# Order of two waits, and the place of the prefix scan, in a two-recurrence kernel on eight cores

### What is the reference?

```python
def _derivative(q, p, drive, coupling, bias):        # oscillator, four times a step
    i_couple = jnp.tanh(q) @ coupling.T
    dq = q - q ** 3 / 3.0 - p + drive + i_couple + bias
    dp = EPSILON * (q + ALPHA - BETA * p)
    return (dq, dp)
...
def cell(h, x):                                      # GRU, once a step
    gi = x @ W_ih + b_ih
    gh = h @ W_hh + b_hh
    ...
    r = jax.nn.sigmoid(i_r + h_r)
    z = jax.nn.sigmoid(i_z + h_z)
    n = jnp.tanh(i_n + r * h_n)
    h_new = (1.0 - z) * n + z * h
...
x = x + attn(...)                                    # layer 0
x = x + ffn(oscillator(cond, x))
x = x + attn(gru(cond, x))                           # layer 1
x = x + ffn(conv(x))
```

### Which lines change?

TensorE waits for the tanh ahead of q; in the first stage of a step VectorE's state waits for the field ahead of the sum, as in the other stages. In the second to fourth stage of a step the scan is issued ahead of the rest if no wide operation stands in the slot; otherwise, and in the first stage, it stays behind it. The cell's reset comes behind the rest and ahead of a scan that stays behind, and ahead of `third`. `in_slots`' `issue` and `tiles_at` now return whether they issued anything.

```diff
     def issue(slot):
+        found = ahead[0] <= slot
         while ahead[0] <= slot:
...
+        return found
...
+                pe.wait_ge(tanh_ready, 4 * t + i + 1)
                 if t or i:
                     pe.wait_ge(q_ready, 4 * t + i)
-                pe.wait_ge(tanh_ready, 4 * t + i + 1)
...
             def state(t, i):
 
-                if i == 0:
-                    dve.wait_ge(sum_ready, 4 * t + i + 1)
                 dve.wait_ge(field_ready, 4 * t + i + 1)
-                if i > 0:
-                    dve.wait_ge(sum_ready, 4 * t + i + 1)
+                dve.wait_ge(sum_ready, 4 * t + i + 1)
...
                 if i == 0:
                     hidden_rest(t)
-                elif i == 2:
-                    reset(t)
                 elif i == 3:
                     difference(t)
...
-                    beside(4 * now + i)
+                    wide = beside(4 * now + i)
                     if now < S:
                         if 4 * now + i < 2 * FLOAT8_SLOTS:
+                            wide = True
                             float8_weights(4 * now + i)
                         elif now >= LAST_FROM and (4 * now + i) % (4 * TILE) in WEIGHT_SLOTS:
+                            wide = True
                             last_weights(len(WEIGHT_SLOTS) * (now // TILE - LAST_FROM // TILE)
                                          + WEIGHT_SLOTS.index((4 * now + i) % (4 * TILE)))
-                    tiles_at(now, i, EARLY)
+                    wide = tiles_at(now, i, EARLY) or wide
                     if t >= 0:
                         before(t, i)
                     if now < S:
+                        if i > 0 and not wide:
+                            polynomials(now, i)
                         tanh_rest(now, i)
-                        polynomials(now, i)
+                    if t >= 0 and i == 2:
+                        reset(t)
+                    if now < S:
+                        if i == 0 or wide:
+                            polynomials(now, i)
                         if i == 2:
                             third(now)
```

More of the change, by code:

```diff
@@ L1889, in tiles_at @@
             def tiles_at(now, i, jobs):
+                found = False
                 for tile in range(TILES):
@@ L1894, in tiles_at @@
                         jobs[at](tile)
+                        found = True
+                return found
             def before(t, i):
```

### Where does the old version spend its time?

The page is one execution under the profiler, slowest core; times in us unless marked ns, Lnnn a source line. Parts: engine busy times, 40 slices in busy tenths (PEclk is TensorE's granted clock), DMA queues, the critical chain, the costliest instruction groups (busy, mean ns, idle before and its releaser), DMA issues.

```text
span 732.6 us, 41807 instructions; the slowest of 8 cores (724.3 to 732.6 us)
## 1 busy us (share of the span) xinstructions
PE 608.3 (83%) x16006; PEld 531.5 (73%) x16006; DVE 534.8 (73%) x3864; ACT 211.5 (29%) x1122; POOL 354.4 (48%) x1372
## 2 busy tenths in 40 slices
PE   7899654788989889888888899998998878989773
PEld 3346433688888888777777888888998877878662
DVE  4574748788788878876777777777777878787645
ACT  2355331123524224322222233222222222322301
POOL 4589774544454444544444444444444445452310
PEclk7555655555555555555555555555555555555557
DMA  6930000000000000000000000000000000000000
GB/s 157 319 103 2 1 1 1 4 4 4 4 5 4 4 5 4 5 4 4 4 4 4 5 4 4 4 5 4 4 4 4 5 4 4 5 4 8 5 1 8
DMA packets 4730, 13.47 MB, mean 18 GB/s; under 512 B 946, under 2 KB 2290, under 8 KB 4404
## 3 DMA queue, kind: packets, MB, share of 16 engines
q1 hardware_dynamic: 4384, 10.60, 4.9%
q10 hardware_dynamic: 148, 0.20, 0.1%
HBM read 10.54 MB, written 0.26 MB: 15 GB/s over the span
## 4 chain that ended last, share of the span: by engine, by line
PE 58%; DVE 11%; issue 9%; ACT 6%; POOL 1%; DVEq 0%; POOLq 0%
PE s_ps L1508 27%; PE s_ps L1529 10%; DVE s_ps L1733 5%; PE s_ps L1599 4%; ACT r_th L1406 4%; PE s_ps L1638 4%; PE s_ps L1616 2%; PE s_ps L2173 2%; PE s_ps L1498 1%; PE s_ps L2211 1%; PE s_ps L2126 1%; DVE r_last_q L1735 1%; PE s_ps L1628 1%; ACT c_n L1471 1%; DVE c_rn L1776 1%
## 5 line engine op out<-in xcount | busy, mean ns | idle before, releaser
L1508 PE MATMUL s_ps<-r_th,w_c_mid 128*128 128x2 bf16 x2048 | 169.4, 165 | 65.4 <-ACT r_th L1406 61.8
L1508 PEld LDWEIGHTS s_ps<-r_th,w_c_mid 128*128 128x128 bf16 x2048 | 139.6, 105 | 89.9 <-DVE r_later L1738 63.8
L1406 ACT ACTIVATE r_th<-s_ps 128x4 f32<-128x4 f32 x511 | 87.4, 171 | 312.4 <-DVE s_ps L1733 311.3
L1508 PE MATMUL s_ps<-r_th,w_c_hi 128*128 128x2 bf16 x2048 | 169.0, 166 | 0.3 <-issue 0.2
L1529 PE MATMUL s_ps<-hidden,w_hh_hi 128*128 128x2 bf16 x1536 | 145.9, 165 | 4.1 <-DVE hidden L1764 3.4
L1529 PE MATMUL s_ps<-hidden,w_hh_mid 128*128 128x2 bf16 x1536 | 145.8, 165 | 1.3 <-issue 1.3
L1508 PEld LDWEIGHTS s_ps<-r_th,w_c_hi 128*128 128x128 bf16 x2048 | 137.3, 105 | 1.5 <-issue 0.8
L1529 PE MATMUL s_ps<-c_h_mid,w_hh_hi 128*128 128x2 bf16 x1536 | 134.9, 165 | 0.9 <-issue 0.9
L1349 POOL TENSOR_TENSOR r_scaled<-r_coef,r_later 128x8 f32<-128x8 f32 x384 | 79.2, 206 | 109.6 <-DVE r_later L1721 108.1
L1508 PE MATMUL s_ps<-r_th_mid,w_c_hi 128*128 128x2 bf16 x2048 | 126.7, 166 | 0.5 <-issue 0.2
L1529 PEld LDWEIGHTS s_ps<-hidden,w_hh_hi 128*128 128x128 bf16 x1536 | 122.1, 104 | 5.9 <-DVE hidden L1764 3.7
(11 more groups left out here) (356 smaller groups left out, 1685.9 us busy)
## 6 DMA issues: line engine op xcount, KB each, us to landing
l_w<-in_w_gate_up SPq DMA_DIRECT2D x1, 1408.0 KB, 18.9
g_w_f<-in_gate_w SPq DMA_DIRECT2D x1, 768.0 KB, 8.0
g_w_f<-in_up_w SPq DMA_DIRECT2D x1, 768.0 KB, 9.9
g_w_f<-in_down_w SPq DMA_DIRECT2D x1, 768.0 KB, 11.9
g_ih<-in_w_ih SPq DMA_DIRECT2D x1, 768.0 KB, 13.9
c_w<-in_w_hh SPq DMA_DIRECT2D x1, 768.0 KB, 16.3
l_qkv<-in_w_qkv SPq DMA_DIRECT2D x1, 768.0 KB, 20.8
l_w<-in_w_down SPq DMA_DIRECT2D x1, 704.0 KB, 20.6
```

What stands on the lines that cost most here:

```text
L1406: nc.scalar.activation(th[:], q, ACT.Tanh).then_inc(tanh_ready, 1)
L1508: return nc.tensor.matmul(out[:, n * B:(n + 1) * B], w[:, m, n * P:(n + 1) * P], x[:, m], start=False, stop=True, skip_group_check=True)
```

### What were the times without the change?

| what | value |
|---|---|
| time, median of 3 runs | 734.72 us (732.12 to 735.81) |
| the profiled execution, its time beside the span of its slowest core | 734.47 us, 732.6 us |
| spans of the eight cores | 724.3 to 732.6 us |
| busy: TensorE, VectorE, GpSimd, ScalarE | 608.3, 534.8, 354.4, 211.5 us |
| oscillator stages, first to last rest on VectorE | 109.2 to 667.9 us |
| TensorE idle ahead of the tanh's first matmul, until the tanh | 61.8 us |
| VectorE idle ahead of the state, until the matmuls (first three stages of a step) | 63.5 us |
| chain that ended last: TensorE, VectorE, ScalarE | 58%, 11%, 6% of the span |

### Did it help?

Run time went down by 3.8%.

| what | after |
|---|---|
| time, median of 4 runs | 706.81 us (705.46 to 708.04), against 734.83 us of the kernel before (4 runs) |
| ratio | 0.9624, 95% interval 0.9593 to 0.9655 |
| the profiled execution, its time beside the span of its slowest core | 706.51 us, 704.5 us |
| oscillator stages, first to last rest | 110.6 to 641.0 us (before 109.2 to 667.9) |
| busy: TensorE, VectorE, GpSimd, ScalarE | 607.6, 531.2, 351.6, 225.0 us |

A forecast was written before the change was run, and what follows sets the result against it. The prediction took the two recurrences to bound the kernel where the change acts, the oscillator's 512 stages following one another. It summed -15 - 5 + 7 + 7, about -6 us, to 728 us, range 716 to 740 us.

The forecast's parts named there:

- TensorE waits for the tanh first: TensorE's wait for the tanh ahead of q: about 0.06 us won per stage waiting for the tanh, 15 us in all.
- 257 stages: Stages where TensorE waits for the tanh: 61.8 us of waiting in waits of about 0.24 us.
- the rest does not stop this: VectorE's rest does not block TensorE's gain: it ends at 402.65, well ahead of the last four matmuls at 402.80.
- VectorE's state in the first stage: Same order of waits on VectorE in each step's first stage: 0.06 us in 128 steps, counted as 5 us won.
- at most 8: Upper limit in us for the gain of VectorE's state in the first stages, 0.06 us in 128 steps.
- The scan ahead of the rest: VectorE's scan before the rest: 7 us lost, and about 7 us of TensorE's gain gone in the reordered stages.
- these are about the ones that are reordered: The 122 stages where VectorE sat idle for the tanh, 0.17 us each, are about those with the scan moved ahead.
- the fear: On VectorE the scan waits for GpSimd's terms and the rest slips: 0.12 us lost a stage, and the 0.06 us gain.
- the half that was assumed: The scan's loss on VectorE was taken for half of the 122 stages, 7 us.
- counted as nothing: The cell's reset moves by one short operation; no gain or loss was put down for it.

### Why was the prediction wrong: it took too many stages as reordered, counted the reset as nothing and took too few stages for the waits?

It said 728 us, 6 us faster, within 716 to 740; measured were 706.8 us, 28 us faster (ratio 0.9624). The main cause is TensorE's order of waits: alone it took the kernel from 735.4 to 717.8 us, ratio 0.9763, 17.4 of the 28 us.

**TensorE waits for the tanh first: predicted -15 us, of which 7 were to be lost again in reordered stages; measured -17.4 us alone.** The mechanism and the size in a stage were right, the number of stages was not. Before, the wait for q sat on the weight load, and the wait for the tanh in a semaphore instruction of its own ahead of it. That instruction started 38 ns after the tanh's end and took 51 ns, and the load came a median 114 ns after the tanh's end. With the tanh's wait on the load it comes after 52 ns: 0.06 us less, in 461 of 511 stages by the traces, those whose load came within 120 ns of the tanh before.

The prediction had 257 stages, by dividing TensorE's 61.8 us of waiting by one wait's 0.24 us. But the 61.8 us are 200 gaps over 0.15 us, a mean 0.31 us each, and a stage in which TensorE shows a shorter gap or none pays the same 0.06 us; these are 261 of the 461.

461 stages of 0.06 us would be 28 us. Two things kept the gain smaller. In the third stage of a step the state, the VectorE operation that the next tanh reads, still waited for VectorE itself, so with this order alone those stages stayed as long as before (mean 1116 ns against 1108), though the load came a mean 50 ns sooner; that is some 7 us. In the second stage the load came a mean 56 ns sooner and the stage became only 24 ns shorter, some 4 us less. The rest, VectorE's remainder of the tanh that the last four matmuls need, is slower there (median 0.20 us), and the last four matmuls then start a median 58 ns after its end, about as close as in any stage of the trace; "the rest does not stop this" failed there. That the predicted 15 us came near the measured 17.4 is luck: too few stages, and nothing given back in them.

The Trainium skill, Perfetto Trace Analysis, section "Per-instruction lifecycle: what the profiler-reported window actually captures", draws the wait of a sequencer-only instruction as held in the sequencer, ahead of the fetch of the next instruction, and that of a matmul or weight load in a wait queue, into which the instruction has been pushed already. By that picture a late wait is cheap on the load and dear ahead of it; the trace agrees, 52 ns against 114.

**VectorE's state in the first stage: predicted -5 us, measured -5.8 us alone** (729.6 against 735.4 us). From the start of the last of the four matmuls to the state it was 272 ns before and 203 after, as in the other stages. The first stages became a mean 68 ns shorter, 8.6 us in sum; the second and fourth became 14 and 13 ns longer and gave part of it back. The prediction's "at most 8" was cut to 5 without a row for it, so that the 5 fits is luck. Both orders together win 25.1 us, about the sum of the two (23.2); the intervals do not tell these apart.

**The scan ahead of the rest: predicted a loss of 7 us and 7 us of gain given up; measured a loss of 4.3 us, by ratio 0.9624 against 0.9565 without the scan's move.** The step "these are about the ones that are reordered" failed. The 122 stages in which VectorE sat idle for the tanh were taken for those with no wide operation, but an idle engine does not tell whether its slot has one. Only 29 stages were reordered: the weight and tile work marks all slots but one of sixteen in the middle of the loop, and idle times fell from 122 to 93, by just these 29. In them the fear was right, and more often than in the half that was assumed: in 26 of the 29 VectorE waits over 0.15 us for GpSimd's terms, the rest starts a mean 0.31 us behind the tanh instead of 0.03, and a stage takes 1202 ns instead of 1014 with the scan behind, 5.5 us in sum. That is 0.19 us a stage, about the 0.12 and 0.06 us that the prediction took; the count was wrong, not the price. The fourth stages, 17 ns shorter than with the scan behind, give back 2.2 us of it. Without the scan's move the kernel took 704.0 us, against 736.2 for the kernel before.

**The cell's reset: "counted as nothing"; measured -6.9 us**, from ratio 0.9659 with both waits to 0.9565 with the reset moved as well. This step failed too. The reset, a short operation of the GRU cell, and the candidate, the cell's next operation, which needs its result, ran back to back just ahead of the third stage's state, 0.19 us apart. A third stage of the kernel before on VectorE:

```profile
401.78 0.16 DVE L1776 SCALAR_TENSOR_TENSOR c_rn<-c_t_r,s_ps 128x4 f32<-128x4 f32 x1
401.97 0.16 DVE L1782 SCALAR_TENSOR_TENSOR c_n_in<-c_rn,s_ps 128x4 f32<-128x4 f32 x1
402.06 0.17 DVE L1733 SCALAR_TENSOR_TENSOR s_ps<-s_ps,r_later 128x4 f32<-128x4 f32 x1
```

In 94 of 121 such stages of the kernel before, the state followed within 0.1 us of the candidate. It was not held up much then: from the last matmul's start to the state a third stage took a mean 256 ns, a second stage 206. With the waits shortened the matmuls' sum came sooner, but the state could not: its median distance from the last matmul grew from 203 to 300 ns. With the reset ahead of the scan, scan and `third` fill the gap, the distance is back at 202 ns, and third stages fall from 1122 to 1036 ns. The waits made this place tighter; on the kernel before, both moves together won only 2.7 us.

Taken one after the other, waits -25.1, reset -6.9 and scan +4.3 us lead from the kernel before to the changed one, -27.7 us. They are steps between ratios that end at the change's own, so that they add up proves nothing further. The miss of 22 us is the loss taken for too many reordered stages (14 predicted, 4.3 measured, about 10 us), the reset (7), and the waits, larger by 5.

Mean stage lengths in ns, worked out from the state's starts on the slowest core of each profile (over the eight cores of one profile such a mean spreads by up to 22 ns):

| kernel | first | second | third | fourth |
|---|---|---|---|---|
| before | 1149 | 1035 | 1108 | 1081 |
| TensorE's order alone | 1090 | 1012 | 1116 | 1016 |
| VectorE's order alone | 1081 | 1049 | 1109 | 1095 |
| both orders | 1025 | 1027 | 1122 | 1016 |
| both orders and the reset | 1025 | 1027 | 1036 | 1044 |
| the whole change | 1018 | 1030 | 1077 | 1026 |

The fourth stages grow when the third ones shrink (1016 to 1044; in the mean of the eight cores 1015 to 1036): there TensorE's first matmul on the tanh starts later, a median 85 ns after the tanh's end instead of 55. That TensorE is then still busy with the cell's matmuls fits, but was not tested.

### What carries over to other kernels?

In a chain of short operations, look at which of two waits sits on the instruction and which in an instruction of its own. In this kernel the one written first sits on it. The wait that ends last belongs there (52 ns from the tanh's end to the load instead of 114), and the gain counts in every stage in which that wait ends last, long or short, as far as nothing else then holds the chain. On an engine in program order, look for two dependent short operations back to back ahead of a critical one, and put independent work between them (6.9 us here). Before you charge a reordering to a number of places, count the places in the code's condition (29), not by an idle time that looks like it (122).

### What did the runs show of the hardware that was not expected?

On the kernel before, a third wait on TensorE ahead of the same weight load, for VectorE's state, made the kernel faster, 725.7 against 736.2 us. The semaphore instruction then held two waits, for the tanh and for the state. It is recorded from a median 40 ns after the state's end, when the tanh was still to come, a median of 212 ns long instead of 51, and the weight load came a median 69 ns after the tanh's end, against 114 ns where the tanh's wait stood there alone and 52 ns where it sat on the load. The Trainium skill, Perfetto Trace Analysis, section "Per-instruction lifecycle: what the profiler-reported window actually captures", says that the recorded start of a sequencer-only instruction is when all its semaphores are satisfied; for this instruction the trace differs, and the measurement decides. Why the second wait ends so cheaply inside a running instruction stays open.
